# Low products of the weight slices: from GpSimd to VectorE

## The edit

GpSimd's `low_of_weights` is removed with all its calls. VectorE's `low_of_first_weights` becomes `low_of_weights(s)`, called directly behind each `high_of_weights(s)`. One semaphore then counts the low products of all slices, in place of two. GpSimd's other work keeps its order.

```diff
-        def wait_w_low(engine, s):
-            engine.wait_ge(*((w_low, s) if s else (w_low_first, 1)))
...
                 if s >= SCALE_SLOTS:
                     sp.wait_ge(w_high, s - SCALE_SLOTS + 1)
-                    wait_w_low(sp, s - SCALE_SLOTS)
+                    sp.wait_ge(w_low, s - SCALE_SLOTS + 1)
...
-            def low_of_weights(s):          # GpSimd
-                pool.wait_ge(scale_in[s % SCALE_SLOTS], (s // SCALE_SLOTS + 1) * 16)
-                pool.wait_ge(val_ready, s + 1)
-                nc.gpsimd.tensor_tensor(W[:, :, 1, slice_cols(s)], val[:, s % 2, :, :].bitcast(F16),
-                                        scale[:, s % SCALE_SLOTS, 1, :].unsqueeze(1).broadcast_to([P, 2, SW]), ALU.mult)\
-                    .then_inc(w_low, 1)
...
-            low_of_weights(1)
             for n in range(NTILES):
-                if n % 2 == 0:
-                    low_of_weights(n // 2 + 2)
...
             low_of_inter(NTILES - 1)
-            for s in range(NTILES // 2 + 2, SLICES):
-                low_of_weights(s)
...
+            def low_of_weights(s):          # VectorE
+                nc.vector.tensor_tensor(W[:, :, 1, slice_cols(s)], val[:, s % 2, :, :].bitcast(F16),
+                                        scale[:, s % SCALE_SLOTS, 1, :].unsqueeze(1).broadcast_to([P, 2, SW]), ALU.mult)\
+                    .then_inc(w_low, 1)
...
             high_of_weights(1)
+            low_of_weights(1)
...
                 elif n < NTILES - 2:
                     high_of_weights(n // 2 + 2)
+                    low_of_weights(n // 2 + 2)
...
                     high_of_weights(DOWN0 + 1)
+                    low_of_weights(DOWN0 + 1)
...
                     high_of_weights(DOWN0 + 2 + m // 17)
+                    low_of_weights(DOWN0 + 2 + m // 17)
```

More of the change, by code:

```diff
@@ L179, in build @@
         qk_low = [sem(f"qk_low{b}") for b in range(NB)]
-        bits_ready, val_ready, w_high, w_low_first, w_low = (
-            sem("bits_ready"), sem("val_ready"), sem("w_high"), sem("w_low_first"), sem("w_low"))
+        bits_ready, val_ready, w_high, w_low = (
+            sem("bits_ready"), sem("val_ready"), sem("w_high"), sem("w_low"))
         scores_ready, max_taken, shift_high, shift_low, shT_ready, shT_kept = (
@@ L612, in code_values @@
                 if s >= 2:
-                    wait_w_low(dve, s - 2)
+                    dve.wait_ge(w_low, s - 1)
                 top = bits[:, :, :].bitcast(I16).rearrange("p a (n e) -> p a n e", e=2)[:, :, :, 1]
@@ L622, in high_of_weights @@
                     .then_inc(w_high, 1)
[L624 to L628, removed]
+            def low_of_weights(s):
+                nc.vector.tensor_tensor(W[:, :, 1, slice_cols(s)], val[:, s % 2, :, :].bitcast(F16),
+                                        scale[:, s % SCALE_SLOTS, 1, :].unsqueeze(1).broadcast_to([P, 2, SW]), ALU.mult)\
+                    .then_inc(w_low, 1)
             def rope_first(pair):
@@ L734, in _ @@
             low_of_first_q()
-            low_of_first_weights()
+            low_of_weights(0)
             code_bits(1)
@@ L827, in gate @@
                     pe.wait_ge(w_high, slice_of_tile(n) + 1)
-                    wait_w_low(pe, slice_of_tile(n))
+                    pe.wait_ge(w_low, slice_of_tile(n) + 1)
                 if n < 2:
@@ L984, in down @@
                     pe.wait_ge(w_high, slice_of_down(n) + 1)
-                    wait_w_low(pe, slice_of_down(n))
+                    pe.wait_ge(w_low, slice_of_down(n) + 1)
                 if n == 0:
```

## The computation

```python
xn = layernorm(x)                                  # x: 16 x 256 x 256
q, k, v = split(xn @ qkv_w.T + qkv_b); q, k = rope(q), rope(k)   # 16 heads of 16
att = softmax(causal(q @ k.T / 4)) @ v
Wg, Wu, Wd = dequant_nvfp4(codes, scales)          # 4-bit codes, one scale for 32 of them
g, u = xn @ Wg.T, xn @ Wu.T                        # hidden size 2048
out = x + att @ out_w.T + out_b + (gelu(g) * u) @ Wd.T
```

## The kernel as it stood

| what | value |
|---|---|
| time, median of 3 runs | 127.21 us (125.31 to 127.42) |
| profiled execution: time, span of its slowest core | 125.62 us, 123.8 us |
| TensorE matmul, busy | 108.1 us (87%) |
| VectorE, busy | 93.8 us (76%) |
| GpSimd, busy | 66.6 us (54%) |
| ScalarE, busy | 51.1 us (41%) |

### One profiled run, no edit

The page is one execution under the profiler, slowest core; times in us unless marked ns, Lnnn a source line. Parts: engine busy times, 40 slices in busy tenths (PEclk is TensorE's granted clock), DMA queues, the critical chain, the costliest instruction groups (busy, mean ns, idle before and its releaser), DMA issues.

```text
span 123.8 us, 2270 instructions; the slowest of 8 cores (122.2 to 123.8 us)
## 1 busy us (share of the span) xinstructions
PE 108.1 (87%) x850; PEld 61.5 (50%) x850; DVE 93.8 (76%) x170; ACT 51.1 (41%) x91; POOL 66.6 (54%) x49
## 2 busy tenths in 40 slices
PE   6917998079999949999979958999999999999991
PEld 2306896023444414444434424446656556889980
DVE  5735990399999999999999999999989972203132
ACT  4058146301333314233344522379866693431220
POOL 7626606426895979595907969839560600212200
PEclk9995899756999999999999999999999999999999
DMA  3696776946378735899101585000000000000023
GB/s 93 169 302 197 170 60 129 286 155 128 104 113 279 219 84 141 145 191 296 44 0 30 124 218 151 0 0 8 5 3 0 5 0 0 5 0 0 0 71 104
DMA packets 10708, 12.48 MB, mean 101 GB/s; under 512 B 1384, under 2 KB 6440, under 8 KB 10696
## 3 DMA queue, kind: packets, MB, share of 16 engines
q1 hardware_dynamic: 10696, 12.33, 39.5%
HBM read 10.32 MB, written 1.97 MB: 99 GB/s over the span
## 4 chain that ended last, share of the span: by engine, by line
PE 47%; DVE 19%; DMA 17%; issue 7%; SPq 5%; ACT 2%; POOL 1%; DVEq 0%; ACTq 0%
PE bank L793 20%; PE bank L974 14%; DMA stack<-qk_space 6%; DMA w_space<-in_qkv_wT 6%; DMA scale<-ws_scales 5%; DVE bits L605 5%; SPq L279 4%; DVE mx L660 3%; PE bank L872 3%; DVE bank L687 3%; PE bank L864 3%; DVE W L620 2%; PE bank L903 2%; PE bank L923 2%; PE bank L944 2%
## 5 line engine op out<-in xcount | busy, mean ns | idle before, releaser
L793 PE MATMUL bank<-xT,W 128*128 128x512 f16 x192 | 46.0, 393 | 4.5 <-issue 4.5
L374 POOL TENSOR_TENSOR W<-val,scale 128x1024 f16<-128x1024 f16 x11 | 24.4, 2220 | 23.8 <-DVE val L615 22.3
L793 PEld LDWEIGHTS bank<-xT,W 128*128 128x128 f16 x192 | 19.2, 101 | 27.2 <-issue 8.1
L974 PE MATMUL bank<-W 128*128 128x256 f16 x192 | 24.7, 273 | 0.0
L473 ACT ACTIVATE gel<-bank 128x512 f32<-128x512 f32 x16 | 9.6, 598 | 31.1 <-PE bank L793 31.1
L396 POOL TENSOR_TENSOR W<-inter,W 128x512 f16<-128x512 f32 x16 | 20.9, 1328 | 0.0
L974 PEld LDWEIGHTS bank<-W 128*128 128x128 f16 x192 | 17.6, 98 | 4.2 <-issue 1.9
L620 DVE TENSOR_TENSOR W<-val,scale 128x1024 f16<-128x1024 f16 x12 | 14.9, 1244 | 5.4 <-DMA scale<-ws_scales 5.3
L605 DVE TENSOR_SCALAR bits<-code 128x512 int32<-128x512 int32 x24 | 15.9, 701 | 0.0
L660 DVE TENSOR_REDUCE mx<-bank 128x2 f32<-128x512 f32 (+1 forms) x24 | 15.4, 680 | 0.0
L490 ACT ACTIVATE qk_space<-bank 128x512 f32<-128x512 f32 x24 | 13.2, 595 | 3.8 <-DVE bank L687 3.8
(11 more groups left out here) (72 smaller groups left out, 109.4 us busy)
## 6 DMA issues: line engine op xcount, KB each, us to landing
code<-in_codes SPq DMA_DIRECT2D x12, 256.0 KB, 6.7
scale<-ws_scales SPq DMA_DIRECT2D x12, 256.0 KB, 6.8
stack<-qk_space SPq DMA_DIRECT2D x4, 256.0 KB, 7.1
ks<-stack SPq DMA_DIRECT2D x12, 64.0 KB, 2.5
qs<-stack SPq DMA_DIRECT2D x12, 64.0 KB, 2.6
xs<-in_x SPq DMA_DIRECT2D x2, 256.0 KB, 3.1
w_space<-in_qkv_wT SPq DMA_DIRECT2D x1, 512.0 KB, 7.2
out<-res SPq DMA_DIRECT2D x4, 128.0 KB, 1.7
```

Source lines behind the costliest of these rows:

```text
L374: nc.gpsimd.tensor_tensor(W[:, :, 1, slice_cols(s)], val[:, s % 2, :, :].bitcast(F16), scale[:, s % SCALE_SLOTS, 1, :].unsqueeze(1).broadc ...
L793: last = mm(dst, lhs(a, pl), rhs(a, pr), start=start and n == 0, stop=stop and n == len(terms) - 1, skip_group_check=True)
L974: last = mm(out_sums(s4, tail), inter16(n, pl)[:, s4 // 2, (s4 % 2) * P:(s4 % 2 + 1) * P], W[:, par, pr, cols], start=n == 0 and s4 % 2 == ...
```

## Forecast, written ahead of the run

TensorE and VectorE were taken to bound the gate and up tiles together. VectorE's 7.5 us less 6.7 less 1.5 made it some 0.7 us lighter; about 1.5 us of waits return, giving 125.3 us, range 122.5 to 127.8.

## Measured

Run time went down by 1.3%.

| | before | after |
|---|---|---|
| median of 20 executions | 125.9 us | 125.25 us |
| ratio, 95% interval | | 0.9865 (0.9833 to 0.9897) |
| profiled execution: time, span of its slowest core | 125.62 us, 123.8 us | 125.53 us, 123.7 us |
| VectorE busy, slowest core | 93.8 us | 91.3 us |
| GpSimd busy, slowest core | 66.6 us | 40.6 us |

By the ratio the kernel became 1.35% faster, about 1.7 us of 125.9. The ratio compares executions of each kernel in which no die was disturbed and which lie within 1.5% of its fastest, nine of the twenty of after. In ten of the other eleven at least one core took 123.2 to 124.4 us, where the nine stay at 122.7 or less; over all twenty the medians differ by only 0.65 us. The profiled execution of after is one of these ten: two cores (0 and 5) began the gate tiles late.

What follows compares the result with a forecast made beforehand.

Steps and rivals of the forecast that it cites:

- TensorE and VectorE run neck and neck: Gate and up tiles: TensorE hardly idles, but its scores wait three times for VectorE's row maximum, 3.9 us in all.
- The excess of 6.7 us of the high products: VectorE's twelve high products: 14.9 us, 8.2 at 0.685 us each; up to 6.7 us return if the excess is waiting.
- The added low products cost 7.5 us: Eleven low products moved from GpSimd to VectorE, where one already took 0.685 us, add 7.5 us.
- GpSimd's shorter backlogs of inter: With low products gone, GpSimd takes each inter at once; VectorE's bits meet smaller backlogs, giving 1 to 2 us.
- The 1.03 us: VectorE's time for two bits without GpSimd's backlog of inter, against 1.85 us for two that met it.
- Of 3.9 us of waits for row maxima about 1.5 come back: TensorE's scores in the gate and up stretch: a lighter VectorE returns about 1.5 us of the 3.9 us waited.
- The strongest way to the other side: GpSimd's inter delays VectorE's bits or low product, 0.8 us in six more tile pairs: 5 us; slower by over 2%: 0.16.

## Review

### Why the prediction was right in time and off in the steps

The main cause of the 1.35% is contention: VectorE's 16-bit products, and often its bits, stand still while GpSimd makes the low products. When GpSimd was given eleven products that nobody reads, at the old places of the changed kernel, the time went from 0.987 of the kernel before to 1.074.

- *The time, 125.3 us in 122.5 to 127.8, and a little faster.* Measured: 125.25 us, ratio 0.9865 (0.9833 to 0.9897). The direction and the size of the change were forecast; that the median came within 0.05 us is luck. The prediction had a median of 127.21 us of three executions for the kernel before, and twenty gave 125.9, from which 1.5 us leave 124.4. Nine of twenty executions after are near that, with a median of 124.2 us; in ten others single cores took 1 to 2 us longer, which the prediction did not foresee, and they lifted the median to 125.25.
- *TensorE and VectorE run neck and neck, and what VectorE saves comes back through TensorE's waits for row maxima.* Right. The wait ahead of the second scores fell from 2.18 to 0.67 us on core 3, a core like most.
- *The excess of 6.7 us of the high products, over 0.685 us each, is waiting for GpSimd.* Right: they fell from 14.9 to 8.2 us on the slowest core, from 15.5 to 8.8 on core 3.
- *The added low products cost 7.5 us, at 0.685 us each.* Mis-sized: 8.4 us more on core 3 (0.7 to 9.1), 10.4 on the slowest core (0.7 to 11.1), since single ones still wait, as one of 2.61 us on the slowest core that met GpSimd's work on q and k.
- *GpSimd's shorter backlogs of inter give 1 to 2 us at the bits, so VectorE's sum is 0.7 us lighter.* This step failed on a typical core, core 3: bits 14.3 to 14.2 us, values 8.3 to 9.1; the relief was 1.9 us at the shifts of the scores and the mask's cast. Counted by these groups, VectorE became 0.5 us heavier there (8.4 - 6.7 - 0.1 + 0.8 - 1.9); its busy time, in which overlaps count once, fell by 1.4. On the slowest cores bits and values did fall, from 25.0 to 20.5 us in sum. The 1.03 us that the prediction took for two bits without a wait still held one: undisturbed they take 0.75. The time came from the order in time: before the first row maximum two high products and a pair of bits had held VectorE for 2.31, 2.51 and 3.04 us, and now take 0.68, 0.68 and 1.12.
- *Of 3.9 us of waits for row maxima about 1.5 come back.* The size was near, 2.0 us from the first gate tile to the last matmuls (medians of the cores 94.7 and 92.7), but the way was not what most cores do. The 3.9 us were those of the slowest core; five cores of eight lost 2.3 to 2.6 us in waits and another 1.7 in 12 matmuls behind the first wait, which took 4.44 us in place of 2.75 at a lower clock. On core 3 these matmuls hold 1.7 of the 2.0 us, and the waits alone 0.3: 0.9 less for row maxima and 0.7 more for an exponential. The clock is no cause of its own, as far as the runs show: the three cores that kept the full clock waited 3.3 to 3.9 us for row maxima and were no faster, and with one of the eleven low products moved to VectorE the two cores that kept it needed 94.6 us from the first gate tile on, the six others 94.3 to 94.4. What came back is VectorE's lag.
- *The strongest way to the other side, GpSimd's inter products in VectorE's way in each pair of tiles.* It came once and not in each pair: on core 3 the bits and values of slice 3 took 1.12 and 1.53 us in place of 0.75 and 0.69 beside low halves of inter, but between 44 and 67 us no product, bits or values took over 0.75. What came was a meeting of another kind that the prediction had not seen, at the first gate tile on some cores.

One meeting alone isn't the cause: with slice 3's low product alone moved to VectorE the ratio was 0.9987 (0.9956 to 1.0018). How the gain divides over the other meetings between slices 2 and 3 was not tried.

### What to carry to other kernels

When two engines shut each other out, cost a move by what the pair takes together: here one product on each side took 1.29 us of VectorE, and both on VectorE take 1.5, without 24 us of GpSimd's work. Look first at the run-up of a stage, where one late result leaves the matrix engine idle; a mean over all slices hides that. Do not book a low clock behind such a wait as a second loss before a core that kept the clock has been compared: with one low product moved, such cores needed 94.6 us and the others 94.3 to 94.4. And ask what the freed engine will start sooner: the work that moved up in GpSimd's queue met the one product that the first tile waited for, on two cores of eight.

### What the runs showed of the hardware that was not expected

- A wait of about 2 us on TensorE was followed by 12 matmuls of 128x512 in 4.44 us, not 2.75, at a granted clock of 0.66 over 5 us. The length of the wait alone didn't decide: core 2 after waited 2.28 us and kept the full clock, and with slice 3's low product alone moved core 5 lost it behind 1.78 us.
- GpSimd is stretched too, and freeing it of the low products did not end that: on core 3 its low halves of inter took 1353 ns on average before and 1382 after, against about 1150 for single ones that met nothing; on the two cores that began late they took 1202 and 1210. With eleven products that nobody reads put back into GpSimd's queue they took 1502 on core 3.
